# Bilinear sampling of a deformable convolution: a table of corner differences, and both steps of the interpolation on VectorE

## The diff under test

The table's row q now holds, contiguous, four vectors of cell q: corner (0,0), the corner below minus it, and the same two for the x difference. TensorE makes four shifted transposes for each of 26 tiles (one bank each, evicted one at a time by ScalarE), VectorE takes the differences in groups of two tiles by two subtractions, and one DMA stores the group with whole rows. Coordinates are clamped to -1..56, where the border's zeros stand in for the masks, so two fractions per tap replace four weights. ScalarE no longer weighs; VectorE does one step along x on 192 elements and one along y on 96, for each of three taps. The work list of the attention block and the spread of the depthwise taps are adapted.

```diff
-SHIFT = (0, 1, ST57, ST57 + 1)
-LEAD = SHIFT[3]
-GT = -(-(58 * ST57) // P)
+SHIFT = (0, ST57, 1, ST57 + 1)
+GT = -(-(58 * ST57 + 1) // P)
+CT = 2
+NG = -(-GT // CT)
...
-    put("corners", NG, 29, 0.7)
+    put("corners", GT, 29, 2.4)
-    put("rows_and_weights", 6, 68)
+    put("rows_and_weights", 4, 69)
...
# sync: the store of a group
-                                for a in range(4):
-                                    row = LEAD + 4 * P * j - SHIFT[a]
-                                    sp.dma_start(corner_d[at.par][row:row + nt * P, a * C:(a + 1) * C].rearrange("(t p) c -> p t c", p=P),
-                                                 cort[:, k, 0:nt, :]).then_inc(s_cor[k], 16)
+                                row = CT * P * g
+                                sp.dma_start(corner_d[at.par][row:row + nt * P, :].rearrange("(t p) c -> p t c", p=P),
+                                             cort[:, k, 0:nt, :, :].rearrange("p t a c -> p t (a c)")).then_inc(s_cor[k], 16)
# tensor
-                    for a in range(min(4, GT - 4 * j)):
-                        q = (4 * j + a) * P
+                    for a in range(4):
+                        q = j * P + SHIFT[a]
                         mm = pe.transpose(bank[:, a * C:(a + 1) * C], aux[0:C, q:q + P], ident[0:C, 0:C])
# scalar
-            def weigh_first(sa, n):
-                wait(act, s_got[k], (sa.use(N_TH, n, RING) + 1) * (16 * THIRD))
-                for a in range(THIRD):
-                    for c in range(2):
-                        g = gbuf[:, k, 4 * a + c, :]
-                        ins = act.activation(g, g, ACT.Copy, scale=wts[:, sa.par, t, THIRD * th + a, c:c + 1])
# vector
+                elif name == "corners" and (j % CT == CT - 1 or j == GT - 1):
+                    cell = cort[:, at.slot(NG, g, YR), 0:nt, :, :]
+                    right, left = (cell[:, :, a:a + 2, :].rearrange("p t a c -> p t (a c)") for a in (2, 0))
+                    dve.tensor_tensor(right, right, left, ALU.subtract).then_inc(s_dif, 1)
+                    wait(dve, s_dif, at.at(2 * NG, 2 * g + 1))
+                    dve.tensor_tensor(cell[:, :, 1::2, :], cell[:, :, 1::2, :], cell[:, :, 0::2, :], ALU.subtract).then_inc(s_dif, 1)
...
-            def weigh(sa, n, c):
-                    dve.tensor_tensor(g[:, :, 0, :], g[:, :, 0, :], g[:, :, 1, :], ALU.add).then_inc(s_mid, 1)
...
-                    ins = dve.scalar_tensor_tensor(out=total, in0=gbuf[:, k, 4 * a + c, :],
-                                                   scalar=wts[:, sa.par, t, THIRD * th + a, c:c + 1],
-                                                   in1=total, op0=ALU.mult, op1=ALU.add)
+            def lerp(sa, n, axis):
+                if axis == 0:
+                    wait(dve, s_got[k], (sa.use(N_TH, n, RING) + 1) * (16 * THIRD))
+                else:
+                    wait(dve, s_mid, sa.at(N_TH, n + 1))
+                for a in range(THIRD):
+                    to, step = (gbuf[:, k, 4 * a + x:4 * a + x + 2 - axis, :].rearrange("p a c -> p (a c)") for x in (0, 2 - axis))
+                    ins = dve.scalar_tensor_tensor(out=to, in0=step, scalar=wts[:, sa.par, t, THIRD * th + a, axis:axis + 1],
+                                                   in1=to, op0=ALU.mult, op1=ALU.add)
```

More of the change, by code:

```diff
@@ L36 @@
 FLAT = NT * P
-SHIFT = (0, 1, ST57, ST57 + 1)
-LEAD = SHIFT[3]
-GT = -(-(58 * ST57) // P)
+SHIFT = (0, ST57, 1, ST57 + 1)
+GT = -(-(58 * ST57 + 1) // P)
 AUXW = GT * P
-NG = -(-GT // 4)
-GRID = LEAD + GT * P
+CT = 2
+NG = -(-GT // CT)
+GRID = AUXW
 KW = W // 2 + 1
@@ L57 @@
 FFT_USES = 2 * 7 + 2 * 8
-N_F = 2 * FFT_USES + NG + N_CV
-RW_STEPS = (0, 6, 11, 15, 21, 23, 25)
+N_F = 2 * FFT_USES + GT + N_CV
+RW_STEPS = (0, 6, 9, 11, 13)
 N_IDX = RW_STEPS[-1]
-N_ROWS = RW_STEPS[4]
+N_ROWS = RW_STEPS[2]
 ZCH = 4 * P
@@ L182, in expand_schedule @@
     for t, name, _ in ATTEND:
-        other[t + DVE_LAG] += {"rows_and_weights": 3.0, "scale": 1.5, "cols0": 0.25, "cols1": 0.25, "pooled": 3.0}.get(name, 0)
+        other[t + DVE_LAG] += {"rows_and_weights": 2.5, "corners": 0.4, "scale": 1.5, "cols0": 0.25, "cols1": 0.25, "pooled": 3.0}.get(name, 0)
     weight = [0.9 if u == KT - 1 else 1.7 for u in range(KT) for _ in range(TAPS1)]
@@ L278, in build @@
         w2o = sb("w2o", [C, 2, CH * W])
-        aux = sb("aux", [AUXC, AUXW])
+        aux = sb("aux", [AUXC, AUXW + SHIFT[3]])
         abuf = sb("abuf", [P, FQ1 * H])
@@ L283, in build @@
         mag = sb("mag", [P, NFREQ])
-        cort = sb("cort", [P, YR, 4, C])
+        cort = sb("cort", [P, YR, CT, 4, C])
         ybase = sb("ybase", [P, 2, NT, C])
@@ L289, in build @@
         zc = sb("zc", [C, 2, ZCH])
-        wts = sb("wts", [P, 2, NT, TAPS, 4])
+        wts = sb("wts", [P, 2, NT, TAPS, 2])
         rowi = sb("rowi", [P, 2, NT * TAPS], I32)
@@ L379, in build @@
         s_pick = sem("s_pick")
-        s_edges = sem("s_edges")
         s_coord = sem("s_coord")
@@ L408, in build @@
         s_fqd = sem("s_fqd")
+        s_dif = sem("s_dif")
         s_cor = [sem(f"s_cor{k}") for k in range(YR)]
@@ L416, in build @@
         s_vturn = sem("s_vturn")
-        s_first = sem("s_first")
         s_mid = sem("s_mid")
@@ L466, in _ @@
             sp.wait_ge(s_zeroed, 1)
[L467 to L472, removed]
+            sp.dma_start(aux[C:AUXC, 0:AUXW], d["planes"]).then_inc(s_coord, 16)
             sp.wait_ge(s_x, 16)
@@ L504, in iteration @@
                                 sp.dma_start(auxg[C + 4:C + 5, 1:57, 1:57], freq_d[None, :, :]).then_inc(s_fq, 16)
[L505 to L509, removed]
+                            if name == "corners" and (j % CT == CT - 1 or j == GT - 1):
+                                g = j // CT
+                                k = at.slot(NG, g, YR)
+                                nt = j + 1 - CT * g
+                                wait(sp, s_dif, at.at(2 * NG, 2 * g + 2))
+                                if g == 0:
                                     sp.sem_inc(s_sturn, 1)
                                     wait(sp, s_mul, at.at(N_TH, -N_TH))
-                                for a in range(4):
-                                    row = LEAD + 4 * P * j - SHIFT[a]
-                                    sp.dma_start(corner_d[at.par][row:row + nt * P, a * C:(a + 1) * C].rearrange("(t p) c -> p t c", p=P),
-                                                 cort[:, k, 0:nt, :]).then_inc(s_cor[k], 16)
+                                row = CT * P * g
+                                sp.dma_start(corner_d[at.par][row:row + nt * P, :].rearrange("(t p) c -> p t c", p=P),
+                                             cort[:, k, 0:nt, :, :].rearrange("p t a c -> p t (a c)")).then_inc(s_cor[k], 16)
                     if tick == START - 1 and old is not None:
@@ L558, in iteration @@
                     last = max(t for t in range(NG) if sa.slot(NG, t, YR) == k)
-                    wait(pool, s_cor[k], (sa.use(NG, last, YR) + 1) * 64)
+                    wait(pool, s_cor[k], (sa.use(NG, last, YR) + 1) * 16)
                 pool.sem_inc(s_pturn, 1)
@@ L986, in attend @@
                     n = F_USE[name, j]
-                    nt = min(4, GT - 4 * j)
-                    k = at.slot(NG, j, YR)
+                    g, a = divmod(j, CT)
+                    k = at.slot(NG, g, YR)
                     wait(act, s_fmm, at.at(N_F, n + 1))
[L991 to L994, removed]
+                    if a == 0:
+                        wait(act, s_cor[k], at.use(NG, g, YR) * 16)
+                    act.activation(cort[:, k, a, :, :].rearrange("p a c -> p (a c)"), banks[F_PLAN[n][0]][:, 0:4 * C],
                                    ACT.Copy).then_inc(s_fev, 1)
@@ L1005, in attend @@
                     act.activation(ybase[:, at.par, t:t + na, :], v[:, :, OFFC + GATC:CO], ACT.Copy).then_inc(s_fev, 1)
-                elif name == "rows_and_weights" and j == 5:
-                    wait(act, s_idx, at.at(N_IDX, RW_STEPS[5]))
+                elif name == "rows_and_weights" and j == 3:
+                    wait(act, s_idx, at.at(N_IDX, RW_STEPS[3]))
                     act.activation(gate[:, at.par, :], gatem[:, :], ACT.Sigmoid, bias=dg2b[:, :]).then_inc(s_sig, 1)
-            def weigh_first(sa, n):
-                t, th = divmod(n, 3)
-                k = sa.slot(N_TH, n, RING)
-                wait(act, s_got[k], (sa.use(N_TH, n, RING) + 1) * (16 * THIRD))
-                for a in range(THIRD):
-                    for c in range(2):
-                        g = gbuf[:, k, 4 * a + c, :]
-                        ins = act.activation(g, g, ACT.Copy, scale=wts[:, sa.par, t, THIRD * th + a, c:c + 1])
-                ins.then_inc(s_first, 1)
             def samples(sa, n):
@@ L1041, in iteration @@
                     if sa is not None:
-                        if tick < N_TH:
-                            weigh_first(sa, tick)
                         if 0 <= tick - LAG_PE < N_TH:
@@ L1076, in _ @@
         def _(dve):
```

(50 more changed lines are left out.)

## The program it belongs to

```python
def _grid_sample_taps(img, px, py):
    x0, y0 = jnp.floor(px), jnp.floor(py)
    wx1, wy1 = px - x0, py - y0
    def gather(ix, iy):
        valid = ((ix >= 0) & (ix < w) & (iy >= 0) & (iy < h)).astype(img.dtype)
...
    out = v00 * ((1 - wx1) * (1 - wy1) * m00)[:, None] + v10 * (wx1 * (1 - wy1) * m10)[:, None] \
        + v01 * ((1 - wx1) * wy1 * m01)[:, None] + v11 * (wx1 * wy1 * m11)[:, None]
    return out
...
offset = _conv(aux, off_w, off_b, (1, 1))
off = offset.reshape(b, 9, 2, h, w)
px, py = xx + off[:, :, 0], yy + off[:, :, 1]
sampled = _grid_sample_taps(y, px, py)
y_def = jnp.einsum('bcthw,oct->bohw', sampled, def_w.reshape(c, c, 9))
z = (1 - gate) * y_base + gate * (y_def + def_b)
```

## Where the time went without the edit

| what | value |
|---|---|
| median of three (lowest to highest) | 13427.64 us (13412.06 to 13434.53) |
| the profiled execution, its span | 13412.5 us |
| busy: PE (matmul), DVE (VectorE) | 11070.7 us (83%), 10308.5 us (77%) |
| busy: POOL (GpSimd), ACT (ScalarE) | 9139.8 us (68%), 8556.2 us (64%) |
| chain that ended last, by engine | PE 45%, ACT 13%, DVE 12%, issue 12%, POOL 8%, DMA 8% |
| mean granted TensorE clock | 0.768 |
| DMA | 953063 packets, 568111 of them under 512 B, 1832.19 MB |

### One profiled run, no edit

How to read it: one execution, slowest core, us unless ns; L and a number is a source line. 1 busy time by engine, 2 the same in 40 slices (tenths; PEclk the granted TensorE clock), 3 DMA queues, 4 the chain that set the end, 5 groups by cost and what they waited for, 6 DMA issues and landing times.

```text
span 13412.5 us, 235909 instructions
## 1 busy us (share of the span) xinstructions
PE 11070.7 (83%) x70022; PEld 9280.4 (69%) x70022; DVE 10308.5 (77%) x23154; ACT 8556.2 (64%) x23657; POOL 9139.8 (68%) x7204
## 2 busy tenths in 40 slices
PE   4888888888888888888888888888888888888840
PEld 2777777777777677777777777777777777777730
DVE  6688777888778878877878877787877878887642
ACT  3566666666666666666666666666666666666642
POOL 0377777777777777777777777777777777777650
PEclk6778877778777777787777887777878778787755
DMA  0244544444544444454444454444445444444569
GB/s 20 76 141 139 148 132 135 130 124 137 146 134 137 135 118 137 140 148 130 139 128 127 137 147 136 133 141 115 140 137 149 133 136 137 119 137 140 157 174 293
DMA packets 953063, 1832.19 MB, mean 137 GB/s; under 512 B 568111, under 2 KB 571935, under 8 KB 936358
## 3 DMA queue, kind: packets, MB, share of 16 engines
q0 software_dynamic: 460800, 1416.04, 36.8%
q1 hardware_dynamic: 490924, 400.06, 10.6%
HBM read 1534.82 MB, written 280.73 MB: 135 GB/s over the span
## 4 chain that ended last, share of the span: by engine, by line
PE 45%; ACT 13%; DVE 12%; issue 12%; POOL 8%; DMA 8%; SPq 0%; ACTq 0%; DVEq 0%; POOLq 0%
PE bank L803 9%; POOL gbuf L571 8%; PE bank L783 8%; ACT gbuf L1017 6%; DMA gbuf<-corner_scratch,rowi 6%; DVE dwo L1146 5%; PE bank L619 5%; PE bank L712 4%; PE bank L795 4%; PE bank L608 3%; PE bank L652 2%; PE bank L687 2%; PE bank L671 2%; DMA xb<-x_scratch 2%; DVE gbuf L1286 2%
## 5 line engine op out<-in xcount | busy, mean ns | idle before, releaser
L571 POOL DMA_INDIRECT gbuf<-corner_scratch,rowi x7200 | 9139.6, 1269 | 3854.4 <-issue 2033.6
L1017 ACT ACTIVATE gbuf<-gbuf,wts 128x96 f32<-128x96 f32 x14400 | 4070.3, 365 | 1231.5 <-DMA gbuf<-corner_scratch,rowi 1213.6
L1146 DVE SCALAR_TENSOR_TENSOR dwo<-hbuf,wdw,dwo 128x1568 f32<-128x1568 f32 x2048 | 3773.8, 1845 | 114.0 <-issue 63.1
L1286 DVE SCALAR_TENSOR_TENSOR gbuf<-gbuf,wts 128x96 f32<-128x96 f32 x14400 | 3721.8, 313 | 102.6
L803 PE MATMUL bank<-wd,samp 97*128 97x96 f32 x14400 | 2335.0, 333 | 486.7 <-ACT zc L1037 485.2
L803 PEld LDWEIGHTS bank<-wd,samp 97*128 97x128 f32 x14400 | 2251.1, 247 | 598.8 <-ACT samp L1026 595.2
L1280 DVE TENSOR_TENSOR gbuf<-gbuf 128x288 f32<-128x288 f32 x2400 | 1093.6, 456 | 1759.8 <-ACT gbuf L1017 1734.2
L783 PE MATMUL bank<-wc,aux 102*128 102x164 f32 x14400 | 2294.9, 318 | 7.7 <-DMA aux<-freq_scratch 7.6
L783 PEld LDWEIGHTS bank<-wc,aux 102*128 102x128 f32 x14400 | 2207.1, 203 | 79.3 <-issue 4.7
L608 PE MATMUL bank<-xb,w1t 96*128 96x392 f32 (+1 forms) x2240 | 1288.5, 673 | 409.0 <-ACT hbuf L866 389.8
L795 PE MATMUL bank<-ident,gbuf 128*96 128x128 f32 x7200 | 1481.6, 324 | 44.0 <-ACT samp L1026 35.2
(11 more groups left out here) (161 smaller groups left out, 10264.1 us busy)
## 6 DMA issues: line engine op xcount, KB each, us to landing
corner_scratch<-cort SPq DMA_DIRECT2D x768, 192.0 KB
gbuf<-corner_scratch,rowi POOLq DMA_INDIRECT x7200
gbuf<-z_scratch SPq DMA_DIRECT2D x32, 1200.0 KB, 12.7
xb<-in_x SPq DMA_DIRECT2D x32, 1176.0 KB, 8.7
x_scratch<-xb SPq DMA_DIRECT2D x32, 1176.0 KB, 5.8
xb<-x_scratch SPq DMA_DIRECT2D x32, 1176.0 KB, 16.6
out<-dwo SPq DMA_DIRECT2D x32, 1176.0 KB, 8.2
z_scratch<-zc SPq DMA_DIRECT2D x192, 192.0 KB
```

Source lines behind the costliest of these rows:

```text
L571: pool.indirect_dma_start(out=gbuf[:, k, 4 * a:4 * a + 4, :].rearrange("p a c -> p (a c)"), out_offset=None, in_=corner_d[sa.par], in_offs ...
L1017: ins = act.activation(g, g, ACT.Copy, scale=wts[:, sa.par, t, THIRD * th + a, c:c + 1])
L1146: dve.scalar_tensor_tensor(out=dst, in0=hb[:, dy:dy + rows, dx:dx + W], scalar=wdw[:, k, tap + 1:tap + 2], in1=dst, op0=ALU.mult, op1=ALU. ...
L1286: ins = dve.scalar_tensor_tensor(out=total, in0=gbuf[:, k, 4 * a + c, :], scalar=wts[:, sa.par, t, THIRD * th + a, c:c + 1], in1=total, op ...
```

## Forecast, written ahead of the run

No engine alone was taken to bound the kernel; GpSimd came closest, with an 11,676 us floor and 1318 us of full ring above. Some 580 us gained gave 12,850 us, range 12,400 to 13,300 us.

## On the chip

Run time stayed within half a per cent, up by 0.41%.

The kernel after takes 13,477.58 us (median of 12 runs, 13,448.17 to 13,508.0), the kernel before 13,421.81 us beside it: the ratio is 1.0041, with a 95% interval of 1.003 to 1.0053. A change that took 4070 us of weighing off ScalarE made the kernel 0.4% slower.

The account below looks back on a forecast made before the run.

Parts of the forecast that it names:

- The step that failed: On GpSimd: gathers, issue and waits for row numbers make 11,676 us that the change hardly touches.
- ScalarE's waits for gathers: ScalarE waits 1214 us for gathers before evicting; removed with its weighing, 4070 us of ScalarE in all.
- GpSimd's waiting for a free slot of the ring: GpSimd finds its ring full because consumers are late: 1318 us above the floor, partly to be regained.
- about half back: Half of 1318 us full ring and some 300 us other waits returns, less part of TensorE's 360 us: some 580 us.
- VectorE's step: VectorE's six interpolation steps per tick cost 1.85 us in place of 2.0 us, 370 us less in all.
- the subtractions: On VectorE, 832 subtractions of 384 elements for the table add about 450 us.
- the transposes for the table: TensorE gains 2496 transposes at 0.14 us each, 360 us.
- stalls of the table's two buffers: Each of 13 groups stalls ScalarE and VectorE 2 us: 830 us; with TensorE's 360 us, 13,700 us; slower by over 0.2%: 0.15.

## Looking back

### Why the prediction was wrong

- **Forecast and outcome.** The forecast was a gain of about 4%, to 12,850 us; the kernel took 13,477.58 us against 13,421.81 us, 0.4% more.
- **The step that failed** took GpSimd's 9140 us of gathers, with 2034 us of issue and 503 us of waiting for row numbers, as a floor that the change hardly touches. The gathers rose to 9850 us with the same instructions and the same transfers. This is the main cause: a gather is held while VectorE runs instructions with two inputs in SBUF (the on-chip memory that holds the tiles) back to back, and the change took away pauses that had let gathers through. Before, the accumulation of corner 3 stood in most ticks directly behind that of corner 2 and waited for it, a pause of 0.04 us; 1214 of the 2092 gathers over 1.2 us ended 0.12 to 0.15 us after such a pause between dependent steps began. After, a depthwise tap stands between the two steps, and these short pauses fell from 2910 to 873. VectorE's long waits in front of the interpolation were not what was lost: 1210 for ScalarE became 1081 for gathers. One gather lasted 13.75 us, until VectorE paused; with VectorE idle a gather takes 0.95 us.
- **What shows it.** With interpolation steps that read one tile instead of two, the multiplications and additions left out, and VectorE's work made up to 10,025 us (10,191 us in the kernel after), the kernel took 12,885.48 us and a gather 1259 ns instead of 1368 ns; with gathers about as long as before (1269 ns), the time comes close to the forecast of 12,850 us. With only the order on VectorE changed, both steps of a tick together so that it pauses between them, and all of the work kept, it took 13,244.26 us and a gather 1302 ns. With the depthwise taps too reading one tile, it took 12,139.05 us and a gather 979 ns.
- **The shared interface.** The Trainium skill, "SBUF — State Buffer", section "Who interferes with whom", says that a VectorE instruction with two SBUF inputs contends with a GpSimd instruction that reads SBUF, since the second input comes through an interface that both share. The trace agrees for a gather whose row numbers lie in SBUF: in the kernel after, gathers exceeded 945 ns by 532 ns on average where they began under a VectorE addition of two SBUF tiles, of 0.56 us, and by 19 ns where one of the two inputs of an instruction of 0.67 us lay in PSUM, TensorE's output memory. By the same page of the Trainium skill, section "Summary: rules for kernel authors", the one of the two that issues second is blocked until the first finishes; here a gather that came late was passed over by VectorE's next instructions as well, for 13.75 us. No run here tells which of the gather's accesses is held.
- **What was right, and what only looks so.** ScalarE's waits for gathers did go. GpSimd's waiting for a free slot of the ring halved, as "about half back" had it, from 1318 to 683 us, a gain of 635 us, and the 710 us of longer gathers took it back; the span grew by 66 us in the two profiles. But the size of that gain is partly luck, since a GpSimd that is late itself finds its ring full less often: with one-input steps and VectorE's work made up, where a gather took 1259 ns, it waited 847 us. VectorE's step was foreseen at 1.85 us a tick and took 1.85 us; the subtractions, foreseen at 450 us, took 463 us; the transposes for the table, foreseen at 360 us more, took 285 us more, and TensorE as a whole 94 us more.
- **The way in which it could end slower** was named as stalls of the table's two buffers, some 830 us, and TensorE's transposes. Without the subtractions and their hand-overs the kernel took 13,314.47 us, 163 us less, and 0.9% faster than the kernel before. So they decide the sign of a net loss of 56 us, but they are a quarter of the 628 us by which the forecast missed, and their busy time was in the forecast. What TensorE's additional transposes cost in time was not run by itself.
- **What could have been read before.** The mean of 1269 ns hid two kinds of gathers: in the kernel before, 4461 of 7200 took under 1 us, and those that began under a depthwise tap exceeded 945 ns by 955 ns each. A duration that depends on what another engine runs is not a constant to put into a sum.

### What to carry to other kernels

When work moves to VectorE beside GpSimd's gathers, look at the spread of the gathers' durations against what VectorE runs at that time, not only at their mean: a wait on VectorE that looks like pure loss can be what lets GpSimd work. If GpSimd's chain sets the time, keep instructions with two SBUF inputs in short runs with a dependent wait between them, or use ones that read a single SBUF tile where the work allows it; here a reordering alone turned 0.4% of loss into 1.2% of gain.

### What was not expected of the hardware

Many held gathers end at one of two fixed times after a pause of VectorE begins. The one of 13.75 us ended 0.83 us after VectorE fell idle, close to the 0.95 us of a whole gather. Of the gathers over 1.2 us in the kernel before, 1293 of 2092 ended 0.12 to 0.15 us and 416 0.79 to 0.85 us after a pause began; in the kernel after 346 and 706 of 2179. The pause need not be long: between dependent depthwise taps, which follow each other every 1.89 us with 0.04 us of pause, one gather after another comes through in 1.58 us, while independent instructions with no pause held one for 13.75 us. One-input sums on VectorE did not hold a gather: with the taps and the steps both replaced by them, the 4522 gathers that began under one took at most 0.97 us.
